# Attention on one core: small diagonal scores of two or four heads in one PSUM bank, with one exponential

**Profiler page.** The page is one execution under the profiler, slowest core; times in us unless marked ns, Lnnn a source line. Parts: engine busy times, 40 slices in busy tenths (PEclk is TensorE's granted clock), DMA queues, the critical chain, the costliest instruction groups (busy, mean ns, idle before and its releaser), DMA issues. The chain is left out here.

```text
span 2901.3 us, 48579 instructions
## 1 busy us (share of the span) xinstructions
PE 2765.0 (95%) x16538; PEld 1912.2 (66%) x16538; DVE 2107.2 (73%) x5590; ACT 1841.9 (63%) x3673; POOL 802.8 (28%) x785
## 2 busy tenths in 40 slices
PE   9999989999999999999999999999889995999991
PEld 7888755665565665665566655565367774999991
DVE  7888889888888988988888888887134443545444
ACT  5666636677777677777776777777545543555554
POOL 8888620110110111111111011011125454133322
PEclk9999979999999999999999999999999998999995
DMA  7787862422431441433342343240053321334327
GB/s 234 263 284 274 290 143 56 108 73 71 109 97 46 110 98 47 107 82 86 83 103 65 69 109 78 51 110 7 11 182 117 104 75 57 90 83 108 73 25 239
DMA packets 259528, 320.32 MB, mean 110 GB/s; under 512 B 70562, under 2 KB 157643, under 8 KB 258000
## 3 DMA queue, kind: packets, MB, share of 16 engines
q1 hardware_dynamic: 241616, 294.02, 36.1%
q0 software_dynamic: 17664, 23.19, 4.1%
HBM read 182.69 MB, written 143.95 MB: 113 GB/s over the span
## 5 line engine op out<-in xcount | busy, mean ns | idle before, releaser
L995 ACT ACTIVATE att_probs<-att_score_bank 128x512 f32<-128x512 f32 (+3 forms) x2560 | 1165.7, 545 | 479.6 <-PE att_score_bank L921 465.8
L1050 DVE TENSOR_REDUCE att_partial_max<-att_max_bank 128x1 f32<-128x512 f32 x1536 | 999.3, 684 | 157.4 <-PE att_max_bank L909 155.2
L921 PE MATMUL att_score_bank<-att_q_st,att_k_st 98*128 98x512 f32 (+3 forms) x1792 | 596.4, 381 | 8.6 <-DMA att_q_st<-att_max_rows 6.3
L909 PE MATMUL att_max_bank<-att_k_st,att_q_st 96*128 96x512 f32 (+3 forms) x1792 | 599.1, 377 | 0.8
L1034 POOL TENSOR_SCALAR_AFFINE_SELECT att_probs<-att_probs 128x512 f32<-128x512 f32 x256 | 162.5, 635 | 1447.7 <-ACT att_probs L995 1447.7
L1054 DVE CUSTOM_DVE_ANT_0 att_edge_sum<-att_max_bank,first_edge 128x128 f32<-128x128 f32 (+3 forms) x1024 | 481.5, 482 | 84.9 <-PE att_max_bank L909 83.2
L937 PE MATMUL att_acc_bank<-att_probs,att_v_st 128*32 128x512 f32 (+3 forms) x5120 | 538.4, 537 | 0.8 <-DVE att_y L1085 0.2
L921 PEld LDWEIGHTS att_score_bank<-att_q_st,att_k_st 98*128 98x128 f32 x1792 | 327.9, 189 | 194.9 <-ACT att_probs L995 102.1
L909 PEld LDWEIGHTS att_max_bank<-att_k_st,att_q_st 96*128 96x128 f32 x1792 | 330.6, 190 | 134.9 <-DVE att_partial_max L1050 44.2
L937 PEld LDWEIGHTS att_acc_bank<-att_probs,att_v_st 128*32 128x32 f32 x5120 | 133.8, 109 | 228.0 <-issue 119.5
L242 POOL TENSOR_TENSOR proj_op_low<-proj_turned,proj_op_high 128x512 fp32r<-128x512 f32 x192 | 244.5, 1299 | 45.6 <-ACT proj_op_high L402 44.4
(11 more groups left out here) (239 smaller groups left out, 4440.1 us busy)
## 6 DMA issues: line engine op xcount, KB each, us to landing
qk_parts<-proj_parts SPq DMA_DIRECT2D x64, 1024.0 KB, 5.1
att_k_st<-qk_parts SPq DMA_DIRECT2D x168, 256.0 KB, 6.4
att_q_st<-qk_parts SPq DMA_DIRECT2D x159, 256.0 KB, 4.4
v_tokens<-proj_v_tok SPq DMA_DIRECT2D x64, 256.0 KB, 4.7
att_v_st<-v_tokens SPq DMA_DIRECT2D x64, 256.0 KB, 7.1
exp_w<-in_ew SPq DMA_DIRECT2D x16, 1024.0 KB, 7.8
first_q<-qk_parts SPq DMA_DIRECT2D x33, 256.0 KB, 4.4
dispatched<-att_empty_rows SPq DMA_DIRECT2D x8, 1036.0 KB, 4.1
```

Source lines behind the costliest of these rows:

```text
L909: nc.tensor.matmul(max_ps[u % MAXB][:, 0:width], q_tile(n)[0:3 * L, j, t * P:(t + 1) * P], k_tile(g, kb)[0:3 * L, j, 0:width], start=True, ...
L921: nc.tensor.matmul(score_ps[h % SCOREB][:, q0:CH], k_tile(g, kt // TT)[:, j, (kt % TT) * P:(kt % TT + 1) * P], q_tile(n)[:, j, q0:CH], sta ...
L995: nc.scalar.activation(probs[:, k % PROBS, j, q0:CH], score_ps[(HG * k + j) % SCOREB][:, q0:CH], ACT.Exp).then_inc(exped, 1)
L1050: nc.vector.tensor_reduce(best, bank[:], AX.X, ALU.max).then_inc(unit_reduced, 1)
```

**Old kernel.**

| what | us |
|---|---|
| median of the timed runs | 2927.85 |
| profiled execution, its own time | 2903.09 |
| its span in the profile | 2901.3 |
| attention in it: first maximum unit to last weighing | 365 to 2095 |
| TensorE busy, whole span | 2765.0 (95%) |
| VectorE busy | 2107.2 (73%) |
| ScalarE busy | 1841.9 (63%) |

**Task.**

```python
att = jnp.einsum('bhql,bhkl->bhqk', q_for_k, k_lat) * L ** (-0.5)
causal = jnp.tril(jnp.ones((T, T), dtype=bool))
att = jnp.where(causal[None, None], att, -jnp.inf)
att = jax.nn.softmax(att, axis=-1)
y_lat = jnp.einsum('bhqk,bhkl->bhql', att, v_lat)
```

**Patch.** Scores are counted in groups. A step of 128 queries makes one group of four heads, a step of 256 queries two groups of two heads, the others one group a head. The matmuls of a group write side by side into one score bank, the last one signals, and one exponential reads the group and writes its heads' strips of `probs`. Groups are 2240 instead of 2560 scores. The maximum units stay one to a bank. The cost model of the search counts groups, and the order is searched anew.

```diff
+def heads_together(k):
+    queries = CH - first_query(k)
+    return HG if queries == P else 2 if queries == 2 * P else 1
+
+GROUPS = [(k, j, heads_together(k)) for k in range(NK) for j in range(0, HG, heads_together(k))]
+NS = len(GROUPS)
+FIRST_GROUP = [GROUPS.index((k, 0, heads_together(k))) for k in range(NK)] + [NS]
...
-        self.score_cost = [self.queries[h // HG] / 2400 + MATMUL for h in range(NS)]
+        self.score_cost = [heads * (self.queries[k] / 2400 + MATMUL) for k, j, heads in GROUPS]
...
-        n = self.queries[k]
-        drained = start + n / 2400 + DRAIN
+        n = heads * self.queries[k]
+        now = start + self.score_cost[h]
+        p.kind, p.now, p.last, p.tiled, p.h = "score", now, now - self.queries[k] / 2400 - MATMUL, False, h + 1
+        drained = now - MATMUL + DRAIN
...
-                nc.tensor.matmul(score_ps[h % SCOREB][:, q0:CH],
-                                 k_tile(g, kt // TT)[:, j, (kt % TT) * P:(kt % TT + 1) * P],
-                                 q_tile(n)[:, j, q0:CH], start=True, stop=True).then_inc(scored, 1)
+                for i in range(heads):
+                    last = nc.tensor.matmul(score_ps[h % SCOREB][:, i * (CH - q0):(i + 1) * (CH - q0)],
+                                            k_tile(g, kt // TT)[:, j + i, (kt % TT) * P:(kt % TT + 1) * P],
+                                            q_tile(n)[:, j + i, q0:CH], start=True, stop=True)
+                last.then_inc(scored, 1)
...
-                pe.wait_ge(exped, HG * (k + 1))
+                pe.wait_ge(exped, FIRST_GROUP[k + 1])
...
-                for j in range(HG):
-                    act.wait_ge(scored, HG * k + j + 1)
-                    nc.scalar.activation(probs[:, k % PROBS, j, q0:CH], score_ps[(HG * k + j) % SCOREB][:, q0:CH],
-                                         ACT.Exp).then_inc(exped, 1)
...
+                act.wait_ge(scored, h + 1)
+                nc.scalar.activation(probs[:, k % PROBS, j:j + heads, q0:CH],
+                                     score_ps[h % SCOREB][:, 0:heads * (CH - q0)].rearrange("p (j n) -> p j n", j=heads),
+                                     ACT.Exp).then_inc(exped, 1)
```

More of the change, by code:

```diff
@@ L531 @@
 MU = [(s, c, j, t, kb) for s in range(SLOTS) for c in range(NC) for j in range(HG) for t in range(TT) for kb in range(c + 1)]
-NK, NS, NU = len(KS), HG * len(KS), len(MU)
+NK, NU = len(KS), len(MU)
 CHUNKS = SLOTS * NC
@@ L628, in score @@
     def score(self, plan):
-        h, k = plan.h, plan.h // HG
+        h = plan.h
+        k, j, heads = GROUPS[h]
         free = plan.exped[0]
-        if h % HG == 0 and KS[k][2] == 0:
+        if j == 0 and KS[k][2] == 0:
             rows = [at for n, at in plan.rows if n == self.of_step[k]]
@@ L637, in score @@
         p = plan.copy()
-        p.kind, p.now, p.last, p.tiled, p.h = "score", start + self.score_cost[h], start, False, h + 1
-        n = self.queries[k]
-        drained = start + n / 2400 + DRAIN
+        n = heads * self.queries[k]
+        now = start + self.score_cost[h]
+        p.kind, p.now, p.last, p.tiled, p.h = "score", now, now - self.queries[k] / 2400 - MATMUL, False, h + 1
+        drained = now - MATMUL + DRAIN
         slot_free = plan.weighed[k - plan.w]
@@ L644, in score @@
         p.exped = p.exped[1:] + (exped,)
-        if h % HG == HG - 1:
+        if j + heads == HG:
             if KS[k][2] >= TT * KS[k][1]:
@@ L679, in followers @@
         u, h, w = plan.u, plan.h, plan.w
-        step = min(h, NS - 1) // HG
+        step = GROUPS[min(h, NS - 1)][0]
         if u < NU and self.of_unit[u] - self.of_step[step] <= QBUF - 2:
             yield self.unit(plan)
-        if h < NS and h // HG - PROBS < w:
+        if h < NS and step - PROBS < w:
             yield self.score(plan)
@@ L879, in _ @@
                 g, c = divmod(load_next, NC)
-                if h == HG * FIRST_STEP[chunk_of(SLOTS - 2, 0)]:
+                if h == FIRST_GROUP[FIRST_STEP[chunk_of(SLOTS - 2, 0)]]:
                     first_rows()
-                if empty_next < EMPTY and h == HG * FIRST_STEP[chunk_of(2 + empty_next, 0)]:
+                if empty_next < EMPTY and h == FIRST_GROUP[FIRST_STEP[chunk_of(2 + empty_next, 0)]]:
                     empty(empty_next)
                     empty_next += 1
-                if load_next < CHUNKS and h == HG * FIRST_STEP[chunk_of(g - 1, 0)] + 12 + 24 * c:
+                if load_next < CHUNKS and h == FIRST_GROUP[FIRST_STEP[chunk_of(g - 1, 0)]] + 12 + 24 * c:
                     load(load_next)
@@ L912, in score @@
             def score(h):
-                k, j = divmod(h, HG)
+                k, j, heads = GROUPS[h]
                 g, c, kt = KS[k]
@@ L973, in _ @@
                         break
-                if h < NS and h in (HG * FIRST_STEP[1], HG * FIRST_STEP[NC]):
-                    pe.wait_ge(ones_set, 1 if h == HG * FIRST_STEP[1] else 2)
+                if h < NS and h in (FIRST_GROUP[FIRST_STEP[1]], FIRST_GROUP[FIRST_STEP[NC]]):
+                    pe.wait_ge(ones_set, 1 if h == FIRST_GROUP[FIRST_STEP[1]] else 2)
                 if h < NS:
@@ L987, in _ @@
             read_next = 0
[L988 to L991, removed]
+            for h, (k, j, heads) in enumerate(GROUPS):
+                q0 = first_query(k)
+                if k >= PROBS and j == 0:
                     act.wait_ge(weighted, k - PROBS + 1)
-                for j in range(HG):
-                    act.wait_ge(scored, HG * k + j + 1)
-                    nc.scalar.activation(probs[:, k % PROBS, j, q0:CH], score_ps[(HG * k + j) % SCOREB][:, q0:CH],
-                                         ACT.Exp).then_inc(exped, 1)
-                    if read_next < CHUNKS and HG * k + j == read_after(read_next):
-                        read_acc(read_next)
-                        read_next += 1
+                act.wait_ge(scored, h + 1)
+                nc.scalar.activation(probs[:, k % PROBS, j:j + heads, q0:CH],
+                                     score_ps[h % SCOREB][:, 0:heads * (CH - q0)].rearrange("p (j n) -> p j n", j=heads),
+                                     ACT.Exp).then_inc(exped, 1)
+                while read_next < CHUNKS and h == read_after(read_next):
+                    read_acc(read_next)
+                    read_next += 1
         @block.gpsimd
@@ L1020, in _ @@
                 g, c, kt = KS[k]
-                while bias_next < CHUNKS and ORDER.scores_before_turn[bias_next] // HG + 1 <= k:
+                while bias_next < CHUNKS and GROUPS[min(ORDER.scores_before_turn[bias_next], NS - 1)][0] + 1 <= k:
                     bias_y(bias_next)
@@ L1030, in _ @@
                 q0 = (kt - TT * c) * P
-                pool.wait_ge(exped, HG * (k + 1))
+                pool.wait_ge(exped, FIRST_GROUP[k + 1])
                 pool.sem_inc(edge_due, 1)
```

**After the run.** The kernel needs nearly the same time, 0.46% less.

Five timed runs of the changed kernel gave a median of 2916.61 us (2913.30 to 2919.29), those of the kernel before on the same chip 2927.85 us (2926.71 to 2931.62): a ratio of 0.9954 with a 95% interval of 0.9942 to 0.9965. Timed a second time it took 2916.70 us against 2927.46 us, 0.9966 (0.9953 to 0.9978).

What follows compares the result with a forecast made beforehand. The prediction took TensorE to bound the attention stage. 11 us from fewer waits and about 1 us in the tail, less costs of grouping and order, summed to about 9 us less: 2919 us, range 2902 to 2934.

Steps and rivals of the forecast that it cites:

- TensorE as the bound: Attention stage: TensorE sets the pace, busy 199.75 of 200 us mid-attention; the change removes no matmul, column or weight load.
- Almost none of ScalarE's saving is on the path: Small-score exponentials in attention: ScalarE saves some 49 us but already idles 78.0 and 73.1 us before them, waiting for TensorE.
- Fewer waits for exponentials, 11 us: Attention score banks: small scores are a fifth of 227 us of waits, 45 us; a quarter counted as gain, 11 us.
- Fewer switches into weighing: TensorE's order in attention: earlier scores may allow fewer, longer weighing bursts; switches appear as 119.5 us issue idle, 430 times.
- The tail's 1 us: End of attention, where no maximum units fill the gaps: grouping saves about 1 us.
- The way to the other side: Attention: 40 more switches into weighing at about 0.3 us, banks held longer, 2940 us; slower by over 0.2%: chance 0.18.
- the sum of 9 us: Whole kernel: the gains, less later first results of groups and possibly worse placed bursts, make it about 9 us faster.

**Why the prediction was right in its range, and where its steps missed.**

**The main cause.** The kernel became 11.2 us faster (2927.85 to 2916.61 us) because TensorE, which sets the pace of the attention, works through the same matmuls in 15.4 us less (mean of two traces each, 1729.8 and 1714.4 us). That comes from the sharing of the score bank and the newly searched order together. The new order sets the small heads of a step back to back; with a bank for every head that same order took 1785.2 us in the attention and 2977.68 us in all, since small heads stop for a bank (the next matmul came 0.81 us after the first of four heads, not 0.40 us), and grouping in the old order took 1734.9 us and 2931.34 us. The starts of the matmuls show where the time lies. Behind the scores of 128 and 256 queries, the stretches up to the next matmul's start add up to 70.3 and 70.2 us in the two traces before, to 61.7 and 61.4 us in the two after, some 9 of the 15.4 us; in the new order with a bank for every head they are 130.8 us. That some other order of single heads would gain as much is not excluded: only one was tried, and in the part where no load stopped it, it went at the pace of before. The 4 us between 15.4 us and 11.2 us are about what two traces of one kernel differ by (3 us).

**TensorE as the bound: held.** 1.0% more matmuls ran in 1400 us while its busy time stayed at 1399 us. No matmul or weight load was removed; only the time between them shrank.

**"Almost none of ScalarE's saving is on the path": mis-sized.** The saving itself came as forecast, 48.8 us for some 49, and the prediction counted almost none of it as gain, since ScalarE stood idle before the small exponentials. But with the new order and shared banks kept and an exponential for each head put back, the kernel took 2921.02 us, 4.3 us more than with one exponential (2916.70 us, timed together), and the attention 8 to 11 us more. The idle time was read as slack; with four exponentials the bank is given back only behind the last of them, and the weight loads for scores waited 96.9 us for exponentials, not 87.4 us.

**Fewer waits for exponentials, 11 us: the relief came, its price was left out.** Weight loads waited 227 us in all for exponentials; the prediction took a fifth of that as relieved by the shared banks and a quarter of the fifth as gain. The waits fell by 36 us (132.3 + 95.2 to 87.4 + 103.8 us), and the 9 us behind the small scores fit the term's size. What the prediction put at nothing is the other pool of banks: the waits of the maximum units' loads for VectorE rose from 120.1 to 158.0 us. Grouping alone, in the order of before, shows what that can cost. It cut the score side's waits from 132.3 to 114.2 us and the stretches behind the small scores to 64.8 us, but raised the waits of the maximum units to 161.4 us and the stretches behind them by 10 us, and the kernel was 0.14% slower. The waits moved from one bank pool to the other; that the heads which used to be separated by units no longer left VectorE time is the likely reason, not shown by itself. In the two orders tried, only the one planned for groups turned the relief into time. Even there the totals of waits (347.6 us before over these four kinds, 349.2 us after) show nothing of the gain, and TensorE reads as busy through nearly all of them (1399 of 1400 us).

**Fewer switches into weighing: came true, had no term of its own, and was priced by a row that doesn't show it.** Weighing is the matmuls of probabilities and values. The prediction held longer bursts of it possible and read a switch as some 0.3 us of the weight loads' issue idle (119.5 us over 430 times). Counted in the order of matmuls, the weighings come in 299 uninterrupted runs instead of 325, yet that idle time didn't fall (123.5 us over 435 times). The starts of the matmuls give the price. Behind a score of 512 columns another score or a unit starts after 236 ns, a weighing after 331 ns; the last matmul of a weighing of 512 queries is followed after 523 ns by a score or unit, after 409 ns by the next weighing (medians of the kernel before). In and out that is 0.21 us a run (0.095 + 0.114), by estimate 5 us for the 26 runs fewer. About 2 us of it lie behind small scores and are in the 9 us above. How the rest divides was not isolated.

**The tail's 1 us: too large.** The prediction gave 1 us to the end of the attention, where no units fill the gaps. From the last maximum unit to the last matmul it is 52.9 and 52.2 us before, 52.7 and 52.0 us after.

**The way to the other side**, the prediction's strongest case for a slower kernel, was 40 more switches into weighing, with 2940 us. There were 26 fewer, but the risk in the searched order was real: another search over single heads gave an order with 47.6 us of stops for loads, and 2993.64 us.

That the sum of 9 us stood near the measured 11.2 us is in part luck: the price at the maximum units was missing, and the ScalarE saving and the switches paid more than was set down for them.

**What to carry to other kernels.**

When the engine that sets the pace reads as busy all the time, compare how many instructions it finishes in the same window: the gain here is 8834 against 8748 matmuls at the same 1399 us of busy time. A change of granularity and a change of order can each cost time apart (2931.34 us for the granularity, 2977.68 us for the order, against 2927.85 us before) and gain some together (2916.61 us), so time each alone before naming the cause. A searched order is as good as what its model counts: a model that left out the loads gave an order of single heads that lost 66 us against before.

**What the runs showed of the hardware that was not expected.**

The stage behind the attention, which no kernel here touched, took 359.6 us in one trace and 382 to 387 us in the other seven. In the short one a small comparison of VectorE with 32 columns never takes more than 194 ns; in a longer one, of the changed kernel, it takes up to 2728 ns. Two timelines of that trace, first of VectorE and then of GpSimd:

```profile
2234.44 0.19 DVE L1541 TENSOR_REDUCE mix_rank<-mix_cand 128x4 f32<-128x32 f32 x1
2234.67 2.72 DVE L1542 TENSOR_TENSOR mix_hot<-mix_rank,mix_rev 128x32 f32<-128x32 f32 x1
2237.42 0.19 DVE L1546 SCALAR_TENSOR_TENSOR mix_rest<-mix_hot,mix_logits 128x32 f32<-128x32 f32 x1
```

```profile
2234.93 2.40 POOL L1305 TENSOR_TENSOR mix_xb<-mix_xr,kept_b_out 128x1024 f32<-128x1024 f32 x1
```

The comparison that starts at 2234.67 ends at 2237.39, just after GpSimd's addition of 2.40 us ends (2234.93 + 2.40 = 2237.33). In the seven longer traces such a comparison met the addition 46 times; each time it took 2.7 to 2.9 us and ended 0.06 us after the addition. In the short trace it met none. That the short trace owes its 23 us to their not meeting fits this, but was not isolated. The Trainium skill's page "GPSIMD Engine Reference", section "Specifications", says that GpSimd shares its SBUF interface with VectorE and that an instruction of VectorE with two SBUF inputs contends for it; the trace agrees, with 2.72 us for what otherwise takes 0.19 us.
